# Matmuls that nobody reads in TensorE's pauses: entry and drain of a block-sparse attention, and a quantized feed-forward

### Which function is being tuned?

```python
h = _layernorm(x) * (1 + ca) + sa
x = x + ga * _L1_attn_ref(h, W_Q, W_K, W_V, W_O)   # 16 heads of 8; blocks of 32; each block of queries
                                                  # attends to one selected block of keys (k = 1)
h = _layernorm(x) * (1 + cb) + sb
x = x + gb * _L1_ffn_ref(h, w_gate, w_up, w_down)

def _L1_ffn_ref(x, w_gate, w_up, w_down):          # 352 hidden features
    gate = fp4_linear(x, w_gate)                   # both operands quantized to fp4 and back,
    y = fp4_linear(x, w_up)                        # in blocks of 16 along the features
    return fp4_linear(_silu(gate) * y, w_down)
```

### What does the change do?

A new function `pe_spare` issues matmuls of the identity with 512 columns of the second attention's weights into a PSUM bank, and signals nobody. Two stand ahead of the entry's first transposes, one behind them, and one behind the transposes of chunks 1 and 2. Four stand ahead of the drain's transposes of pair 0 and one behind them. In the feed-forward one stands ahead of and one behind the transposes of each of the pairs 1 to 7. Two waits, for the weights and for the end of the preparation of `wdT`, are added ahead of the first.

```diff
+        def pe_spare(pe, bank, n, width=4 * P):
+
+            for _ in range(n):
+                pe.matmul(ps[:, bank, 0:width], ident[:], wattn[1][:].rearrange("p k e -> p (k e)")[:, 0:width],
+                          start=True, stop=True)
+
         def pe_entry(pe):
...
             pe.wait_ge(mod[1]["bc_read"], 6)
+            pe.wait_ge(s_in["attn"], 32)
+            pe.wait_ge(ffn["wdT"], 2 * NB)
+            pe_spare(pe, 5, 2)
             transposed(0)
+            pe_spare(pe, 5, 1)
             pe.wait_ge(blk["consts"], 8)
             for c in range(NCHUNK - 1):
                 pe_block_queries(pe, c)
                 transposed(c + 1)
+                if c + 2 < NCHUNK:
+                    pe_spare(pe, 5, 1)
...
                 if s == NB + 1:
+                    pe_spare(pe, 2, 4)
                     pe_q_T(pe, 0)
+                    pe_spare(pe, 2, 1)
                     pe_gate_up(pe, 0, 0)
...
             for s in range(2, NPAIR + 5):
                 if s - 1 < NPAIR:
+                    pe_spare(pe, (s - 1) % 2, 1)
                     pe_q_T(pe, s - 1)
+                    pe_spare(pe, s % 2, 1)
                 if 0 <= s - 5 < NPAIR:
                     a_T(s - 5)
```

### What does the profiler show before the change?

The page is one execution under the profiler, slowest core; times in us unless marked ns, Lnnn a source line. Parts: engine busy times, 40 slices in busy tenths (PEclk is TensorE's granted clock), DMA queues, the critical chain, the costliest instruction groups (busy, mean ns, idle before and its releaser), DMA issues.

```text
span 456.5 us, 10883 instructions
## 1 busy us (share of the span) xinstructions
PE 378.6 (83%) x4196; PEld 235.8 (52%) x4196; DVE 296.7 (65%) x693; ACT 228.1 (50%) x473; POOL 187.5 (41%) x280
## 2 busy tenths in 40 slices
PE   7698999999999998799989998677777656666764
PEld 4345555555555545656556666524455544335553
DVE  6655857877787714467955545833677773989961
ACT  6223556665666674261123335764554553567551
POOL 5700000152454256206707777610002566576752
PEclk9677799999999999979999999955799976779899
DMA  6133031110221269001122310200000000000001
GB/s 168 46 51 48 5 46 58 54 39 21 64 70 35 68 191 302 0 1 41 46 77 84 96 34 12 82 0 1 3 4 6 3 3 0 0 1 13 23 25 34
DMA packets 22011, 21.16 MB, mean 46 GB/s; under 512 B 3047, under 2 KB 16619, under 8 KB 21960
## 3 DMA queue, kind: packets, MB, share of 16 engines
q1 hardware_dynamic: 20284, 18.21, 15.1%
q0 software_dynamic: 1504, 2.12, 1.4%
q10 hardware_dynamic: 172, 0.14, 0.2%
HBM read 12.80 MB, written 6.27 MB: 42 GB/s over the span
## 4 chain that ended last, share of the span: by engine, by line
PE 65%; DVE 15%; ACT 8%; issue 7%; DMA 2%; POOL 1%; ACTq 1%; DVEq 0%; POOLq 0%
PE ps L790 9%; PE ps L775 8%; PE ps L883 8%; PE ps L1505 4%; PE ps L2106 3%; PE ps L1368 2%; PE ps L1701 2%; PE ps L1520 2%; DVE arena L1420 2%; PE ps L646 2%; PE ps L1710 2%; PE ps L1379 2%; ACT arena L1796 2%; PE ps L1723 1%; PE ps L2130 1%
## 5 line engine op out<-in xcount | busy, mean ns | idle before, releaser
L984 DVE TENSOR_REDUCE arena<-ps 128x2 f32<-128x512 f32 x128 | 82.7, 686 | 37.5 <-PE ps L775 36.6
L1063 ACT ACTIVATE arena<-ps 128x512 f32<-128x512 f32 x128 | 69.9, 595 | 41.8 <-PE ps L790 41.8
L775 PE MATMUL ps<-arena 32*128 32x256 f32 x512 | 82.8, 427 | 3.9 <-DVE arena L984 3.5
L790 PE MATMUL ps<-arena 32*128 32x256 f32 x512 | 70.9, 408 | 0.0
L775 PEld LDWEIGHTS ps<-arena 32*128 32x128 f32 x512 | 52.0, 195 | 12.0 <-DVE arena L984 5.9
L790 PEld LDWEIGHTS ps<-arena 32*128 32x128 f32 x512 | 43.7, 188 | 19.6 <-issue 17.5
L1230 POOL DMA_INDIRECT routed<-arena x31 | 32.9, 1062 | 21.6 <-DVE arena L1562 12.1
L883 PE MATMUL ps<-arena 128*9 128x256 f32 (+1 forms) x512 | 40.1, 387 | 0.7 <-ACT arena L1072 0.7
L2106 PE MATMUL ps<-wmod,arena 128*128 128x352 f32 x64 | 27.9, 589 | 6.8 <-ACT arena L2164 3.3
L1368 PE MATMUL ps<-hT,weights 128*128 128x512 f32 x64 | 32.3, 638 | 0.0
L1901 POOL TENSOR_TENSOR x<-x,arena 128x256 f32<-128x256 f32 x8 | 5.9, 732 | 54.7 <-DVE arena L1868 54.7
(11 more groups left out here) (297 smaller groups left out, 830.9 us busy)
## 6 DMA issues: line engine op xcount, KB each, us to landing
slots<-zeros SPq DMA_DIRECT2D x8, 258.0 KB, 9.2
arena<-slots SPq DMA_DIRECT2D x16, 129.0 KB, 2.2
bc<-mod_rows SPq DMA_DIRECT2D x8, 256.0 KB, 3.1
weights<-in_wgu SPq DMA_DIRECT2D x8, 256.0 KB, 3.6
arena<-arena SPq DMA_DIRECT2D x26, 64.0 KB
x<-in_x SPq DMA_DIRECT2D x4, 256.0 KB, 6.1
weights<-in_wdn SPq DMA_DIRECT2D x2, 512.0 KB, 7.4
arena<-routed SPq DMA_DIRECT2D x4, 256.0 KB, 3.7
```

Source lines behind the costliest of these rows:

```text
L775: return pe.matmul(NAT_BANK[(4 * group + j) % 3][:, qt * SEQ:(qt + 1) * SEQ], qp[32 * r_:32 * r_ + 32, b // 2, g, at + qt * P:at + (qt + 1 ...
L790: return pe.matmul(t_bank(4 * group + r_)[:, kt * SEQ:(kt + 1) * SEQ], kp[32 * r_:32 * r_ + 32, b // 2, g, at + kt * P:at + (kt + 1) * P], ...
L984: dve.tensor_reduce(by_head[:, :, NAT_ROWS[j], g2], NAT_BANK[fill % 3].rearrange("p (t k) -> p t k", t=TPB), AX_X, ALU.max).then_inc(s["na ...
L1063: act.activation(prob[fill % 10], t_bank(fill), ACT.Exp, scale=SCALE).then_inc(s["exp"], 1)
```

### How fast was the old version?

| | before |
|---|---|
| time, median of 3 (lowest to highest) | 464.36 us (462.93 to 464.55) |
| profiled execution: time, span | 458.25 us, 456.5 us |
| TensorE matmul (PE), busy share of the span | 378.6 us, 83% |
| VectorE (DVE) | 296.7 us, 65% |
| ScalarE (ACT) | 228.1 us, 50% |
| GpSimd (POOL) | 187.5 us, 41% |
| mean granted TensorE clock | 0.901 |

### What was expected?

Bounds: TensorE and ScalarE taking turns at half clock in the second attention's entry, VectorE in the feed-forward. Terms -4.4 - 1 + 4.5 - 2 = -2.9 us gave 461.5 us, range 456.5 to 466.5.

### Faster or slower?

Change in run time: +1.7%.

| | before | changed |
|---|---|---|
| median of 22 executions each (lowest to highest) | 463.56 us (452.35 to 465.55) | 461.46 us (458.48 to 468.75) |
| mean of the same executions | 462.71 us | 462.30 us |
| profiled execution: time, span | 458.25, 456.5 us | 461.72, 460.0 us |
| TensorE busy, share of the span | 378.6 us, 83% | 394.9 us, 86% |
| VectorE busy | 296.7 us, 65% | 295.9 us, 64% |

The comparison gives a ratio of 1.0171 with an interval of 1.0101 to 1.0242. It keeps only executions within 1.5% of the fastest of each kernel, which for the kernel before are two of 22 (452.35 and 455.71 us), and the kernel before, compared in the same way with itself, came out at 1.0113 (1.0026 to 1.0200), so I read all executions. Their medians differ by -2.1 us (-3.7 to +0.1, 95%, by resampling the executions), their means by -0.4 us (-2.0 to +1.4).

What follows compares the result with a forecast made beforehand.

Steps and rivals of the forecast that it cites:

- The entry, forecast at -4.4 us: Second attention's entry: spares fill pauses, clock stays up, three turns each save 1.03 us of query matmul and about 0.43 of transposes.
- the selection at -1 us: Selection behind the entry, with no spares: may give 1 us more.
- the way to a slower kernel that was feared: Entry's clock falls anyway, spares take 2.07 us in 1.11 us pauses, drain pays four at half clock: about 469 us; slower 0.2.
- The drain, forecast at +4.5 us: Drain: four spares on the path cost 6.2 us, the fifth some 0.4; two gate/up halves behind give back about 2.
- the 6.2 us forecast for two at half and two at full clock: Drain's four spares before the transposes: 2 x 2.07 + 2 x 1.04 us on the path to the gate.
- The feed-forward, forecast at -2 us: Feed-forward: spares lie in pauses, gate/up falls from 5.08 to 2.54 us, VectorE idles only about 1 us; 2 with last pair.
- The other 1 us, for the last pair: Feed-forward's last pair: counted in to bring the gain from VectorE's idle time of about 1 us to 2 us.
- the sum: Entry -4.4, selection -1, drain +4.5 and feed-forward -2 give -2.9 us for the kernel.
- the -7.4 us of gains forecast: The forecast savings: entry -4.4, selection -1 and feed-forward -2 us, without the drain's +4.5.

### Why the prediction missed

**The main cause of what was measured.** The change keeps TensorE's clock up in the entry and in the feed-forward, but the drain gives back what the entry gains, the feed-forward's pairs take no less time although their matmuls are faster, and the last four steps, where a low clock costs 4 to 5 us, got no spares. In traced executions the entry and selection take 21.64 us for 24.15 or 22.21, the drain 10.49 for 7.53 or 7.06, the seven pairs 46.05 for 46.08 or 46.16: -0.6 to -2.5, +3.0 to +3.4 and at most -0.1 us. The last pair and the end take 30.41 us in the changed kernel, and 26.06 and 30.58 us in two executions of the kernel before. Medians of 22 executions moved from 463.56 to 461.46 us, means from 462.71 to 462.30. Four spare matmuls at the end alone, on the kernel before, took 464.36 us to 458.3 us, a ratio of 0.985 (0.9793 to 0.9907).

**The entry, forecast at -4.4 us and the selection at -1 us.** The mechanism was right: with the pauses filled the query matmuls take 1.13 us for 2.07, and the spares nearly fit, so that the way to a slower kernel that was feared, half clock all the same and spares of 2.07 us in pauses of 1.11, did not come. Only the first two, held up by the added wait, make the first transposes start 0.26 us later behind the preparation of `wdT` (4.18 us for 3.92). The size was wrong. From the last 12 matmuls that prepare `wdT`, just ahead of the entry, to the selection's first matmul it is 16.30 us for 18.35, -2.05; the selection takes 5.34 us for 5.80. The step that failed took each turn to shrink by all that TensorE saves, 1.46 us. ScalarE was nearly as slow: TensorE now waits 0.89 us for its normalised tiles, and two turns take 3.21 and 3.77 us for 4.01 and 4.24. The same 0.89 us stands in an execution of the kernel before whose clock rose without any spare. That one took 22.21 us for the entry and selection, for the clock was low in the first query matmul only; beside it the gain is 0.6 us. Of four traced executions without spares in the entry two took 24.15 and 24.22 us and two 22.21 and 22.10.

**The drain, forecast at +4.5 us.** Right in kind: the four spares stand in the chain with 5.05 us, and the drain grows by 3.0 us. They cost less than the 6.2 us forecast for two at half and two at full clock: 5.05 us is about what one at 2.07 and three at 1.02 us take. Without them, in the changed kernel, the drain took 6.78 us and the median was 460.61 us; put alone into the kernel before they made it 11.04 us and the median 465.07 beside 464.36 us. The medians show 0.7 to 0.9 us of it where the traces show 3 or more. Executions differ by more than that, so how much the four cost on average stays open.

**The feed-forward, forecast at -2 us.** This step failed for the execution it was read from. The third pair's gate/up fell as forecast, 5.08 to 2.58 us, and the seven pairs take 46.05 us for 46.08. The forecast counted about 1 us in which VectorE was idle as gain. VectorE did wait 1.12 us, for ScalarE's activation of the slow gate/up, and in the changed kernel it doesn't: the gate/up ends at 396.4 us and VectorE, busy with other work, comes to its result at 398.46, which is 14.92 us after the projection of sequence 7 for 16.12. But the time didn't stay won: to the next pair's gate/up it comes 22.68 us after that projection for 22.69. Two instructions behind the one that no longer waits, one that took 0.22 us takes 1.42; it ends 0.07 us after an instruction of GpSimd that started at 400.25 and took 1.39 us. That GpSimd holds it up is read from these times, and no run tested it. The other 1 us, for the last pair, had no row behind it. Over all eight traced executions the pairs take 46.05 to 46.08 us with these spares and 46.08 to 47.43 without: a gain of 0 to 1.4 us, by which clock the execution would have had. The times show little of it: with the entry's spares alone the median was 461.08 us, with one in the drain and the feed-forward's 14 besides 460.61 us.

**The end, not in the sum.** The prediction took the end from the one execution that had been profiled. There the last pair and the end take 26.06 us, at full clock. In a second execution of the same kernel they take 30.58 us, and in the changed kernel 30.41, with the last projections at 2.93 us for 1.60. A profiled execution of 458.25 us beside a median of 464.36 us was the sign: that execution, with a mean granted clock of 0.901, was not the usual one. Of 29 other executions of this kernel only three had a clock of 0.90 or more, and they took 454.92, 455.73 and 457.62 us. Sums worked out from its rows and then taken off the median mix two executions with different clocks. That the median landed at the forecast 461.5 us is therefore luck: of the -7.4 us of gains forecast the traces bear out a third or so at most, their three stretches add up to +0.4 and +2.8 us beside the two executions of the kernel before, and the mean says -0.4 us.

### What carries over to other kernels?

In this kernel work that keeps a clock up paid where it filled a pause on the path and TensorE's own time came next: four matmuls of 1.02 us in the last steps brought 6 us by the medians. Under a nearly always busy VectorE 14 of them brought 0 to 1.4 us in the traces, and four in front of a transpose that was ready stood on the path with 5.05 us. So put such a matmul where TensorE waits for another engine, and not ahead of work that is ready. Before a trace is used for clocks, compare its execution with the median; if they are 6 us apart, take a second trace.

### What did the runs show of the hardware?

The same instructions ran at 2.4 GHz in one execution and at 1.2 GHz in another of the same kernel: the last projections 1.60 and 2.93 us, the second query matmul of the entry 2.07 and 1.12 us. The Trainium skill says in "TensorE: Matmul & The Clock Gate", Part 1 (The HAM clock gate), that the monitor's window runs freely and isn't reset by a kernel's start, so that the same kernel shows different numbers of slow matmuls from run to run. The traces agree that the slow matmuls differ from run to run, with the numbers just given; no run here shows the window itself.

No long pause was needed to lose the clock. At the end TensorE pauses 0.61 and 0.95 us, and 1.07 to 1.37 us once, between groups of 0.85 and 1.60 us, and five of the six traced ends without spares fell to 1.2 GHz; with the 0.95 us filled by one matmul of 1.02 us, both traced ends stayed at 2.4 GHz.
